# Seven block products for eight in z's matrix product, with the sums of y's blocks on GpSimd

### Which function is being tuned?

```python
# x (64, 64, 1024): images, channels, positions
y = conv1d(x, weight, kernel 9, padding 4, 4 groups) + cond @ c_weight.T + bias
z = y @ W.T + b                              # W 1024 x 1024, on the last axis
u = y @ A[e]                                 # 8 experts of rank 16
m = sum over e of p[e] * (u[e] @ B[e])
gamma = minimum(0.5 * norm(z) / (norm(m) + 1e-6), 1)
out = x + z + gamma * m
```

### What does the change do?

The first six of z's eight inner chunks form a 2 x 2 block product for steps f = 2 to 15: rows are the two tiles, columns the two halves, and the inner dimension two blocks of three chunks. Strassen's scheme in Winograd's form works it out in seven block products of 3 chunks, for eight; chunks 6 and 7 stay as they were. The weights' block sums (T1 to T3 and N4) are formed once, on GpSimd. The sums S1 to S4 of y's blocks are formed in each step by `sums` on GpSimd, and split by `s_high` and `s_low`. z has four PSUM banks. Products gather in them: ScalarE seeds a bank with b, copies one bank's running sum into the next (`pass_on`), and keeps one partial product in SBUF (`keep_e`), which `gather_z` adds to the tiles' second halves. Biases are no longer added by VectorE: `seed` writes the convolution's odd part and its bias into the bank before `conv_rest` adds to it. Steps 0 and 1 stay without block products. There are 24 + 24 warming matmuls after 7 that open the banks, for 46 + 23.

Cut to the loops of the steps and the new functions that they call:

```diff
@@ TensorE
+            def classical(f, par, w, h, chunks):
+                return onto(z_ps[:, 2 * w + h, :],
+                            [(y_tile(y_hi, s_hi, f, par, k, w), y_tile(y_lo, s_lo, f, par, k, w),
+                              w_block(w_hi, wc_hi, k, h), w_block(w_lo, wc_lo, k, h)) for k in chunks])
+
+            def plain(f, par, w, h):
+                return classical(f, par, w, h, range(PLAIN, KT))
+
+            def product(bank, left, right):
+                return onto(z_ps[:, bank, :], [(*left(i), *right(i)) for i in range(SU)])
...
             def step(t, par, turn):
-                f, fp = t - 1, 1 - par
-                u(f, fp)
-                for part in range(3):
-                    z(f, fp, 0, 0, part)
-                conv(t, 0)
-                z(f, fp, 0, 0, 3)
-                for part in range(3):
-                    z(f, fp, 0, 1, part)
-                conv(t, 1)
-                z(f, fp, 0, 1, 3)
...
+                f, r = t - 1, t - 3
+                pe.wait_ge(y_lo_ready, 4 * f + 2)
+                pe.wait_ge(z_seeded[0], f + 1)
+                product(0, y_of(par, 0, 0), w_of(B11)).then_inc(p1_done, 1)
+                m(f - 1, 1)
+                conv_odd(t, 0)
+                pe.wait_ge(z_seeded[1], f + 1)
+                product(0, y_of(par, SU, 0), w_of(B21))
+                plain(f, par, 0, 0).then_inc(z_done[0], 1)
+                conv_rest(t, 0)
+                u(f, par)
+                pe.wait_ge(s_lo_ready, 2 * r + 2)
+                product(1, s_of(S2), t_of(T2)).then_inc(p6_done, 1)
+                pe.wait_ge(u_lo_ready, f + 1)
+                conv_odd(t, 1)
+                pe.wait_ge(e_seeded, r + 1)
+                product(0, s_of(S1), t_of(T1)).then_inc(p5_done, 1)
+                pe.wait_ge(z_seeded[2], f + 1)
+                product(2, s_of(S3), t_of(T3)).then_inc(p7_done, 1)
+                conv_rest(t, 1)
+                conv_odd(t, 2)
+                product(1, s_of(S4), w_of(B22))
+                plain(f, par, 0, 1).then_inc(z_done[1], 1)
+                m(f, 0)
+                conv_rest(t, 2)
+                conv_odd(t, 3)
+                pe.wait_ge(z_seeded[3], f + 1)
+                product(2, y_of(par, SU, 1), w_of(N4))
+                plain(f, par, 1, 0).then_inc(z_done[2], 1)
+                conv_rest(t, 3)
+                plain(f, par, 1, 1).then_inc(z_done[3], 1)
@@ ScalarE
+            def seed(t, g):
+                act.wait_ge(odd_done, odd_count(t, g))
+                act.wait_ge(y_turned, group_count(t, g) - 1)
+                for n in range(NB):
+                    put = act.activation(conv_bank(t, g)[:, n, :, :],
+                                         odd_ps[:, n, :].unsqueeze(1).to_broadcast([P, 2, I]), ACT.Identity,
+                                         bias=row_add[:, g, bass.ds(t * NB + n, 1)])
+                put.then_inc(conv_seeded, 1)
...
+            def pass_on(src, dst, done, f):
+
+                act.wait_ge(done, f - 1)
+                act.wait_ge(z_squared[dst], f)
+                copy(z_ps[:, dst, :], z_ps[:, src, :]).then_inc(z_seeded[dst], 1)
...
             def step(t, par, turn):
                 f = t - 1
...
+                pass_on(0, 1, p1_done, f)
+                s_high(f, 1)
+                seed(t, 0)
+                square_m(f - 1, 1)
+                square_bank(f, 0)
+                seed_e(f)
+                x_high(t, 2)
                 u_high(f)
-                x_high(t, 2)
-                y_high(t, par, 0)
+                y_high(t, 1 - par, 0)
+                pass_on(1, 2, p6_done, f)
+                seed(t, 1)
+                keep_e(f)
+                pass_on(2, 3, p7_done, f)
+                seed(t, 2)
+                seed_a(f + 1)
                 x_high(t, 3)
-                y_high(t, par, 1)
-                square_z(f, 0)
+                y_high(t, 1 - par, 1)
+                square_zb(f, 0)
                 square_m(f, 0)
+                seed(t, 3)
                 if more:
                     x_high(t + 1, 0)
-                y_high(t, par, 2)
+                y_high(t, 1 - par, 2)
+                square_bank(f, 2)
                 if more:
                     x_high(t + 1, 1)
-                y_high(t, par, 3)
-                square_z(f, 1)
-                square_m(f, 1)
+                s_high(t, 0)
+                y_high(t, 1 - par, 3)
+                square_zb(f, 1)
@@ VectorE, its step after the change
+                x_low(t, 1)
+                y_low(f, par, 3)
+                s_low(f, 1)
+                add_z(f, par, 0, turn)
+                turn_y(t, 0)
+                finish(f - 1, 1 - par, 1)
+                x_low(t, 2)
+                u_low(f)
+                y_low(t, 1 - par, 0)
+                turn_y(t, 1)
+                x_low(t, 3)
+                y_low(t, 1 - par, 1)
+                gather_z(f, 0)
+                turn_y(t, 2)
+                if more:
+                    x_low(t + 1, 0)
+                y_low(t, 1 - par, 2)
+                finish(f, par, 0)
+                add_z(f, par, 2, turn)
+                turn_y(t, 3)
+                s_low(t, 0)
+                gather_z(f, 1)
@@ GpSimd
+            def sums(f, g0):
+
+                done = 8 * f + 4 * g0 - 16
+                one, two = (yt[:, s, :, :].rearrange("p n (k o) -> p k n o", k=KT) for s in (g0, 2))
+                pool.wait_ge(y_turned, group_count(f, 2 + g0))
+                if not is_step(4 * (2 * f + g0), 16):
+                    pool.wait_ge(s_lo_ready, 2 * f + g0 - 4)
+                pool.tensor_tensor(s_raw[:, S1], two[:, 0:SU], two[:, SU:PLAIN], ALU.add).then_inc(s_steps, 1)
+                pool.tensor_tensor(s_raw[:, S3], one[:, 0:SU], two[:, 0:SU], ALU.subtract).then_inc(s_steps, 1)
+                pool.wait_ge(s_steps, done + 1)
+                pool.tensor_tensor(s_raw[:, S2], s_raw[:, S1], one[:, 0:SU], ALU.subtract).then_inc(s_steps, 1)
+                pool.wait_ge(s_steps, done + 3)
+                pool.tensor_tensor(s_raw[:, S4], one[:, SU:PLAIN], s_raw[:, S2], ALU.subtract).then_inc(s_steps, 1)
...
             def step(t, par, turn):
                 f = t - 1
-                more = not (isinstance(t, int) and t == STEPS - 1)
+                more = not is_step(t, LAST)
+                sums(f, 1)
+                differ(t, 2)
+                differ(t, 3)
+                roots(f - 1, 1)
                 if more:
                     differ(t + 1, 0)
-                add_x(f, 1 - par, 0, turn)
+                add_zb(f, par, 0, turn)
                 roots(f, 0)
-                for g in range(1, G):
-                    if more:
-                        differ(t + 1, g)
-                add_x(f, 1 - par, 1, turn)
-                roots(f, 1)
+                sums(t, 0)
+                if more:
+                    differ(t + 1, 1)
+                add_zb(f, par, 1, turn)
```

More of the change, by code:

```diff
@@ L113, in build @@
[L113 to L119, removed]
@@ L120, in build @@
-        x_added, norms_ready, last_squared = sem("x_added"), sem("norms_ready"), sem("last_squared")
-        block = ctx.enter_context(nc.Block())
[L124 to L127, removed]
+        odd_done, conv_done, u_done, m_done = (sem(s) for s in ("odd_done", "conv_done", "u_done", "m_done"))
+        p1_done, p5_done, p6_done, p7_done = (sem(s) for s in ("p1_done", "p5_done", "p6_done", "p7_done"))
@@ new lines, in build, with is_step, loop @@
+        s_steps, s_hi_ready, s_lo_ready, u_hi_ready, u_lo_ready = (
+            sem(s) for s in ("s_steps", "s_hi_ready", "s_lo_ready", "u_hi_ready", "u_lo_ready"))
+        m_squared, z_summed, norms_ready, gamma_steps, out_ready, m_free = (
+            sem(s) for s in ("m_squared", "z_summed", "norms_ready", "gamma_steps", "out_ready", "m_free"))
+        block = ctx.enter_context(nc.Block())
+        def is_step(t, *values):
+            return isinstance(t, int) and t in values
+        def loop(engine, step):
+            with engine.Fori(0, (STEPS - 4) // 2) as pair:
+                step(pair * 2 + 3, 0, pair + 1)
+                step(pair * 2 + 4, 1, pair + 1)
+            step(LAST, 0, LAST // 2)
@@ new lines, in w_raw, with w_block, raw_piece @@
+        def w_raw(k):
+            piece = early_pieces[:, k, :] if k < 4 else late_pieces[:, k - 4, :]
+            return piece.rearrange("p (k o) -> p k o", k=2)
+        def w_block(main, plain, k, h):
+            if k >= PLAIN:
+                return half_of(plain[:, k - PLAIN, :], h)
+            return main[:, ((B11, N4), (B21, B22))[k // SU][h], k % SU, :]
+        def raw_piece(k, h):
+            for part, chunks in enumerate(PIECES[h]):
+                if k in chunks:
+                    return ffn_w[4 * h + part, :, chunks.index(k) * BANK:(chunks.index(k) + 1) * BANK]
@@ L308, in u @@
+                bank = conv_bank(0, g)
+                onto(bank[:, :, 0, :], [(*t0, even_hi[:, :, 0:I], even_lo[:, :, 0:I]), (*t1, odd_hi, odd_lo)])
```

(237 more changed lines are left out.)

709 lines of the change are left out of this document (391 added, 318 removed).

### Where does the old version spend its time?

How to read it: one execution, slowest core, us unless ns; L and a number is a source line. 1 busy time by engine, 2 the same in 40 slices (tenths; PEclk the granted TensorE clock), 3 DMA queues, 4 the chain that set the end, 5 groups by cost and what they waited for, 6 DMA issues and landing times.

```text
span 535.9 us, 8074 instructions
## 1 busy us (share of the span) xinstructions
PE 520.8 (97%) x2777; PEld 449.2 (84%) x2777; DVE 347.6 (65%) x543; ACT 184.8 (34%) x292; POOL 209.8 (39%) x196
## 2 busy tenths in 40 slices
PE   7789999999999999999999999999999999999994
PEld 7677888888888888888888888888888888888883
DVE  5998485784747667474775748577474767748423
ACT  6463343323433323342332424332243332333211
POOL 2673444243444325344233544324344432533220
PEclk9989999999999999999999999999999999999998
DMA  8715242231414223132231413223141422331101
GB/s 282 313 41 194 82 157 80 100 119 59 157 39 154 82 83 132 59 131 65 105 130 47 169 44 133 79 98 118 59 159 38 156 80 98 118 99 63 54 21 58
DMA packets 20892, 56.98 MB, mean 106 GB/s; under 512 B 2320, under 2 KB 2960, under 8 KB 20880
## 3 DMA queue, kind: packets, MB, share of 16 engines
q1 hardware_dynamic: 20880, 56.83, 30.3%
HBM read 40.05 MB, written 16.78 MB: 106 GB/s over the span
## 4 chain that ended last, share of the span: by engine, by line
PE 91%; DVE 5%; issue 3%; POOL 1%; ACT 0%; DVEq 0%; POOLq 0%
PE z_ps L276 62%; PE conv_ps L276 8%; PE side L276 8%; PE m_ps L276 8%; PE odd_ps L276 4%; PE m_ps L340 1%; DVE yT_lo L543 1%; DVE wt_lo L543 1%; DVE xs_lo L543 1%; POOL x_keep L749 0%; DVE yt L566 0%; DVE y L578 0%; DVE a_lo L543 0%; DVE y L558 0%; PE side L359 0%
## 5 line engine op out<-in xcount | busy, mean ns | idle before, releaser
L276 PE MATMUL z_ps<-wt_hi,yT_hi 128*128 128x512 f32 x512 | 200.3, 391 | 3.7 <-DVE yT_lo L543 3.7
L762 POOL TENSOR_TENSOR x_in<-x_in 128x256 f32<-128x256 f32 x120 | 100.9, 863 | 259.7 <-DMA x_in<-in_xc 259.7
L276 PE MATMUL z_ps<-wt_lo,yT_hi 128*128 128x512 f32 x512 | 200.1, 391 | 0.0
L276 PE MATMUL z_ps<-wt_hi,yT_lo 128*128 128x512 f32 x512 | 199.2, 389 | 0.0
L276 PEld LDWEIGHTS z_ps<-wt_hi,yT_hi 128*128 128x128 f32 x512 | 96.4, 188 | 22.1 <-POOL wt_lo L769 2.4
L276 PEld LDWEIGHTS z_ps<-wt_hi,yT_lo 128*128 128x128 f32 x512 | 96.2, 188 | 20.6
L276 PEld LDWEIGHTS z_ps<-wt_lo,yT_hi 128*128 128x128 f32 x512 | 96.4, 188 | 17.0
L425 ACT ACTIVATE xs_hi<-x_in 128x768 fp32r<-128x768 f32 (+1 forms) x62 | 52.1, 841 | 149.5 <-PE conv_ps L276 143.5
L749 POOL TENSOR_TENSOR x_keep<-x_keep,zb 128x1024 f32<-128x1024 f32 x29 | 70.7, 2438 | 32.3 <-DVE zb L599 32.3
L425 ACT ACTIVATE yT_hi<-yt 128x512 fp32r<-128x512 f32 x64 | 40.5, 633 | 121.1 <-DVE yt L566 121.1
L543 DVE TENSOR_TENSOR xs_lo<-x_in,xs_hi 128x768 fp32r<-128x768 f32 (+1 forms) x62 | 72.4, 1168 | 5.0 <-ACT xs_hi L425 4.8
(11 more groups left out here) (67 smaller groups left out, 628.6 us busy)
## 6 DMA issues: line engine op xcount, KB each, us to landing
x_keep<-in_x SPq DMA_DIRECT2D x32, 512.0 KB, 3.8
x_in<-in_xc SPq DMA_DIRECT2D x62, 258.0 KB, 2.7
out<-x_keep SPq DMA_DIRECT2D x31, 512.0 KB, 2.6
stage<-in_w SPq DMA_DIRECT2D x4, 512.0 KB, 6.3
x_keep<-in_w SPq DMA_DIRECT2D x4, 512.0 KB, 10.5
stage<-in_xc SPq DMA_DIRECT2D x2, 258.0 KB, 5.3
zb<-in_toep SPq DMA_DIRECT2D x4, 128.0 KB, 4.7
b_rows<-in_b SPq DMA_DIRECT2D x1, 512.0 KB, 9.4
```

The lines of the kernel that those rows point to most:

```text
L276: mm = pe.matmul(ps, a, b, start=(first and i == 0 and k == 0), stop=(last and i == len(pairs) - 1 and k == 2))
L762: pool.tensor_tensor(differences(t, g, s), even_blocks(t, g)[:, :, s:s + I], odd_blocks(t, g), ALU.subtract).then_inc(differences_ready, 1)
```

### What were the times without the change?

| | before |
|---|---|
| median of 3 runs (lowest to highest) | 538.78 us (538.31 to 539.34) |
| the profiled execution: its time, its span | 538.0 us, 535.9 us |
| mean granted TensorE clock | 0.994 of full speed |
| TensorE matmul, busy | 520.8 us (97%) |
| VectorE, ScalarE, GpSimd, busy | 347.6 (65%), 184.8 (34%), 209.8 (39%) us |
| chain that ended last, by engine | TensorE 91%, VectorE 5%, no visible wait 3%, GpSimd 1% |
| TensorE's waits in the whole span | 7.9 us |

### What was expected?

TensorE was taken to bound the kernel; 4.5 us of waits against 2.06 us saved made a step 2.4 us worse, 34 us in 14 steps, plus some 3 us at the start: 575 us, 8 times in 10 between 547 and 602.

### What happened to the run time?

The edit cost 16.5% of the run time.

| | before | after |
|---|---|---|
| median (lowest to highest), 4 runs each | 538.54 us (537.68 to 539.34) | 627.81 us (624.55 to 630.21) |
| ratio after to before, 95% interval | | 1.165 (1.159 to 1.172) |
| span of the profiled execution | 535.9 us | 622.7 us |
| mean granted TensorE clock | 0.994 | 0.939 |
| TensorE matmul, busy | 520.8 us (97%) | 533.5 us (86%) |

The account below looks back on a forecast made before the run.

Parts of the forecast that it names:

- The saving: TensorE in 14 steps: Strassen takes away 9 of 96 z matmuls, 2.06 us a step, about 29 us in all.
- the 4.5 us of waits: TensorE in each step: waits for other engines' queues and hand-offs, 4.5 us against 2.06 us saved, 2.4 us worse.
- the wait before the second product: First m to next step's first pass-on: queues about 11.9 us, TensorE's work about 10.4, so it waits 1.5 us.
- 1.4 us for the seed: Before the rest of the first convolution: 6.2 us from gathered z to seed against TensorE's 4.8, 1.4 us more.
- 0.8 us for u's low part: On VectorE, u's low part queued behind the previous tile's end: costs about 0.8 us a step.
- The start: Before the loop: the weights' sums, twelve GpSimd operations of 1.4 us, may delay the start by some 3 us.
- The strongest way to the other side: Queues run far enough ahead of TensorE to hide the waits; whole saving comes, about 514 us; faster given 0.22.

### Why the prediction had the direction right and the size wrong

**The main cause, shown.** The change lets TensorE depend in every step on short hand-offs from other engines, and three of them come late, each in an in-order queue behind other work: the first copy between PSUM banks (the pass-on) and the convolution's seed (its odd part and bias, written into the bank) on ScalarE, and u's low part on VectorE. In the changed kernel it is the first that shows, with 3.9 us in each of the twelve steps. With nothing changed but the order of instructions on ScalarE, GpSimd and VectorE the kernel took 538.8 us instead of 627.8, and a step 30.4 us instead of 37.1. The 89 us are thus the price of the order, not of the added work.

**The saving was right.** The prediction counted nine matmuls, 2.06 us a step, less for TensorE. With these three hand-offs moved forward a step takes 30.39 us where it took 31.78: 1.4 us won. The other 0.6 us stand around a step's first m, which still waits for VectorE's end of the previous tile: it begins 0.72 us after the matmul before it (323.07 to 323.79) where 0.23 is usual, and its six matmuls take 1.51 us where 1.36 is. Before, TensorE had no such wait; the prediction's sum does not name it.

**The step that failed: the 4.5 us of waits.** It put the lost step at 31.8 + 2.4 = 34.2 us; it was 37.1. By the starts of its matmuls a step lost 7.2 us to late hand-offs and slow matmuls, not 4.5. The term that was mis-sized most is the wait before the second product, for the first pass-on. Its sum followed GpSimd's queue (square, roots, block sums, differences) and gave 1.5 us; the trace has 3.9. GpSimd had done its last difference at 329.04, but the high part of x that the sum put right behind it began only at 331.08. The queue that mattered was another: VectorE's end of the previous tile (about 1.9 us with its three small operations), then an addition (0.7 us), then ScalarE's square of that bank (0.8 us), and only then those parts. With the block sums cut to a twelfth the first wait stayed at 3.9 us and a step was only 1 us shorter, so the sums were the wrong suspect.

The prediction left TensorE's clock out too: it was granted 0.50 behind that wait, and 15 matmuls took 1.7 us longer. This was not what its sum lacked, though. With the wait filled by 30 extra matmuls a step the clock stayed at 1.00 and a step at 37.0 us, because the seed then came 1.7 us late.

**Waits do not add up.** The prediction added 1.4 us for the seed and 0.8 us for u's low part to the first wait. In the step of the changed kernel that was read they show as about 0.2 and 0.3 us, hidden behind the first. Taking the first away alone, by moving the pass-on forward, let the seed's wait come up at 5.7 us, and the kernel took 640.3 us. With the seed, the sums' high part and the block sums moved forward as well, the first two waits went and u's came up at 2.7 us; the kernel took 591.3 us. With u's high and low part moved forward too it took 538.8 us: these last two moves, on top of the others, were worth 52.5 us. Other combinations were not tried.

**The start.** The prediction allowed 3 us for it. Outside of twelve steps of the loop the span has 177.8 us after and 154.5 before (535.9 - 12 x 31.78), 23 us more; 17.8 us of that are still there with all three hand-offs moved forward (536.9 - 364.6 = 172.3 us), which is why 1.4 us a step won only brought it level. The traces show that the u of step 1 starts 13.4 us later than before in the changed kernel and 13.9 us later with the hand-offs moved forward. In the changed kernel a wait of 6.2 us for the low part of step 0's u stands ahead of it, and one of 4.6 us for a seed behind it. This was only read and not tried; what causes the delay stays open.

**The strongest way to the other side** was named as the queues running far enough ahead, at about 514 us. In another order the waits in the loop are hidden but for the 0.6 us at the first m; the time was then 538.8 us, and most of the 25 us between lie outside of the twelve steps (17.8 us more there than before).

The Trainium skill, in "TensorE: Matmul & The Clock Gate", section "HAM oscillation — how this bites in real kernels", tells that a kernel whose TensorE waits in every round of its loop can begin each round at the lower clock. This case agrees, with clock 0.50 in the window behind the 3.9 us wait of a step. Yet by that rule alone one would expect the 1.7 us a step back from filling the wait; with 30 matmuls put into it, the clock at 1.00, the kernel took 630.6 us and a step 37.0 us, where the changed kernel took 627.8 and 37.1.

### What carries over to other kernels?

When a change makes the first engine depend on short hand-offs from others, follow each hand-off through the queue that gives it, in program order, with every instruction that stands in front and what that one waits for; an engine that is idle half of the time can still be the late one. Take away late hand-offs together, or look for the next one before judging: with three late ones, moving two (and the block sums) still left 52.5 of 89 us on the table, and moving one alone made the kernel 12 us slower. A wait's total in the profile is only what shows behind the waits before it, not what the hand-off costs.

### What did the runs show of the hardware that was not expected?

GpSimd and VectorE lengthened each other's operations. VectorE's low part of x took 0.96 us while GpSimd stood idle (345.59 in the kernel after) and 1.19 us where block sums ran beside it (325.04); a block sum of 192 columns took 0.58 us alone (337.67) and 1.31 us beside that low part (325.37):

```profile
325.04 1.19 DVE L851 TENSOR_TENSOR xs_lo<-x_in,xs_hi 128x768 fp32r<-128x768 f32 x1 [2.87 <-ACT xs_hi L593]
...
325.37 1.31 POOL L1108 TENSOR_TENSOR s_raw<-s_raw,yt 128x192 f32<-128x192 f32 x1
...
337.67 0.58 POOL L1108 TENSOR_TENSOR s_raw<-s_raw,yt 128x192 f32<-128x192 f32 x1
...
345.59 0.96 DVE L851 TENSOR_TENSOR xs_lo<-x_in,xs_hi 128x768 fp32r<-128x768 f32 x1 [0.24 <-DVE x_keep L928]
```

The Trainium skill, in "SBUF — State Buffer", section "Who interferes with whom", has a VectorE instruction with two SBUF inputs contend with a GpSimd instruction that reads SBUF. This trace agrees as far as the 1.31 and 1.19 us go: both operations read two SBUF tiles. For the block sums it did not decide the time: with most of their columns left out a step was 1 us shorter.

The slow stretch behind a long wait cost nothing where the next hand-off was late anyway: with the granted clock kept at 1.00 by filler matmuls, against 0.93, a step stayed at 37.0 us.
